# Layer 1's VectorE round reordered, with signs and slot offsets from the rank products, logits read in PSUM and epsilon folded into other steps

**Profile.** How to read it: one execution, slowest core, us unless ns; L and a number is a source line. 1 busy time by engine, 2 the same in 40 slices (tenths; PEclk the granted TensorE clock), 3 DMA queues, 4 the chain that set the end, 5 groups by cost and what they waited for, 6 DMA issues and landing times.

```text
span 379.9 us, 7615 instructions
## 1 busy us (share of the span) xinstructions
PE 263.6 (69%) x2100; PEld 194.2 (51%) x2100; DVE 239.9 (63%) x962; ACT 182.0 (48%) x507; POOL 155.9 (41%) x183
## 2 busy tenths in 40 slices
PE   2417539888876999778989768878788522999200
PEld 1305326665553887677878434545444211899200
DVE  6857837888887676765777468988887750011161
ACT  2122426666544666555678346555655220655050
POOL 8931000344444640335700477144435562145460
PEclk9857969999999999999999989999999855999855
DMA  5274994647593344325534436334453002211191
GB/s 131 57 126 102 203 237 118 192 147 214 149 267 127 100 116 105 103 65 146 149 91 117 119 84 201 99 113 118 119 154 111 31 30 69 64 36 35 60 262 44
DMA packets 70745, 45.74 MB, mean 120 GB/s; under 512 B 8801, under 2 KB 67182, under 8 KB 70704
## 3 DMA queue, kind: packets, MB, share of 16 engines
q1 hardware_dynamic: 66416, 37.62, 38.7%
q0 software_dynamic: 3584, 7.18, 6.3%
q10 hardware_dynamic: 704, 0.46, 0.5%
HBM read 21.93 MB, written 15.62 MB: 99 GB/s over the span
## 4 chain that ended last, share of the span: by engine, by line
PE 38%; DVE 32%; issue 8%; DMA 7%; SPq 6%; ACT 5%; POOL 2%; DVEq 0%; ACTq 0%; POOLq 0%
PE ps L759 8%; PE ps L768 7%; DVE mx L947 5%; PE ps L827 4%; PE ps L836 3%; SPq L413 3%; DVE x L955 3%; DVE xl L1153 3%; DVE st L960 2%; PE ps L749 2%; PE ps L565 2%; PE ps L668 1%; DMA qst<-ql 1%; DVE x L1122 1%; PE ps L583 1%
## 5 line engine op out<-in xcount | busy, mean ns | idle before, releaser
L1645 POOL DMA_INDIRECT xs<-xl,slot x32 | 32.1, 1002 | 62.2 <-DVE slot L1107 54.9
L1571 ACT ACTIVATE hT<-ps,b 128x128 f32<-128x128 f32 x124 | 38.7, 364 | 24.2 <-PE ps L759 24.0
L1672 POOL DMA_INDIRECT hT<-ys,yrow x32 | 32.2, 1007 | 40.8 <-DVE yb L1342 23.1
L1659 POOL DMA_INDIRECT xs<-xl,slot x32 | 31.6, 988 | 41.1 <-DVE slot L1111 33.8
L947 DVE TENSOR_REDUCE mx<-ps 128x8 bf16<-128x512 f32 x64 | 43.0, 681 | 7.9 <-PE ps L583 7.7
L1516 ACT ACTIVATE pT<-ps 128x512 f32<-128x512 f32 x64 | 37.1, 593 | 20.9 <-PE ps L618 20.1
L759 PE MATMUL ps<-xbT,w1b 128*128 128x128 f32 x248 | 40.0, 284 | 6.5 <-ACT xbT L1460 4.3
L768 PE MATMUL ps<-w,hT 128*128 x248 | 40.3, 285 | 0.6 <-ACT hT L1571 0.3
L759 PEld LDWEIGHTS ps<-xbT,w1b 128*128 128x128 f32 x248 | 32.7, 192 | 12.0 <-issue 5.8
L583 PE MATMUL ps<-kst,qst 128*128 128x128 bf16 x256 | 25.0, 230 | 15.3 <-DVE kst L875 7.4
L768 PEld LDWEIGHTS ps<-w,hT 128*128 128x128 f32 x248 | 32.5, 191 | 3.8 <-issue 3.2
(11 more groups left out here) (220 smaller groups left out, 611.0 us busy)
## 6 DMA issues: line engine op xcount, KB each, us to landing
w<-in_L_ffn_W SPq DMA_DIRECT2D x24, 256.0 KB
xb<-xs SPq DMA_DIRECT2D x62, 64.0 KB, 2.3
ys<-yb SPq DMA_DIRECT2D x14, 256.0 KB, 2.3
qst<-qh SPq DMA_DIRECT2D x48, 64.0 KB, 2.7
qst<-qm SPq DMA_DIRECT2D x32, 64.0 KB, 2.7
xs<-hT SPq DMA_DIRECT2D x4, 512.0 KB, 5.3
w<-in_L_ffn_W SPq DMA_DIRECT2D x16, 128.0 KB
ys<-hT SPq DMA_DIRECT2D x4, 512.0 KB, 6.1
```

Of the source, the lines that this page charges most:

```text
L1571: i = fn(m.h0[:, J % 2, g * P:(g + 1) * P], [PT_[0], PT_[1], PO][J % 3][:, g * P:(g + 1) * P], ACT.Relu, bias=m.b1_0[:, bass.ds(e, 1), g])
L1645: pool.indirect_dma_start(xs0[b // SPLIT], bass.IndirectOffsetOnAxis(ap=m.slot[:, 2 * b + t, k:k + 1], axis=0), m.xl[:, b % 2, 0, t, 0:D], ...
L1659: pool.indirect_dma_start(xs1, bass.IndirectOffsetOnAxis(ap=m.slot[:, 2 * b + t, k:k + 1], axis=0), xl[:, k, t, :], None, bounds_check=E1N ...
L1672: pool.indirect_dma_start(m.yl[:, b % 4, k, t, :], None, ys0[b // SPLIT], bass.IndirectOffsetOnAxis(ap=m.yrow[:, 2 * b + t, k:k + 1], axis=0),
```

**Timings so far.**

| | before |
|---|---|
| median of three runs | 385.14 us (383.43 to 389.31) |
| the profiled execution | 381.76 us, span 379.9 us |
| busy over the span | PE 263.6, VectorE (DVE) 239.9, ScalarE (ACT) 182.0, GpSimd (POOL) 155.9 us |
| chain that ended last, by engine | PE 38%, DVE 32%, issue 8%, DMA 7%, SPq 6%, ACT 5%, POOL 2% |
| layer 1's rounds, 238 to 306 us | DVE busy 55.4 of 68.0 us, PE 52.2, ACT 34.7, POOL 30.1 |
| full round, 259.35 to 270.26 us | DVE busy 9.91 of 10.91 us |
| last two rounds, 289.54 to 296.55 and 296.55 to 303.56 us | DVE busy 5.03 and 5.01 of 7.01 us each |

**Reference program.**

```python
x = x + _L0_xattn_ref(_layernorm(x), ctx, ...)
x = x + _L0_ffn_ref(_layernorm(x), ...)     # 16 experts, top 2
x = x + _L1_xattn_ref(_layernorm(x), ctx, ctx, masks, ...)
x = x + _L1_ffn_ref(x, ...)                 # 8 experts, top 2, capacity 256
...
def _layernorm(x, axis=-1, eps=1e-05):
    m = jnp.mean(x, axis=axis, keepdims=True)
    v = jnp.var(x, axis=axis, keepdims=True)
    return (x - m) / jnp.sqrt(v + eps)
...
# _L1_ffn_ref
vals, idx = jax.lax.top_k(jax.nn.softmax(xf @ Wg), 2)
for k in range(2):
    oh = jax.nn.one_hot(idx[:, k], E)
    pos = jnp.cumsum(oh, axis=0) - 1 + counts[None, :]
    keep = (oh == 1) & (pos < CAPACITY)
    ...
```

**Change tried.** The slot regions of layer 1 grow from 768 to 4,096 rows per expert, and no slot is pushed out of bounds any more; the rank products on PE use a positive triangle for first choices and a negative one for second choices, with the offset as a starting count, so that the product is the signed slot offset (eight small products for four). The three `sides` steps and a slot step are gone, the logits are read where PE left them, and epsilon is added inside ScalarE's logarithm and inside a Newton step. Layer 1's VectorE order is a new one: residual and its statistics come early, the Newton steps and `rows_out` ahead of the last maximum, ranks and slots behind it, and the returned rows are added a round earlier in two parts. ScalarE computes the guess earlier in layer 1's round, and copies the mask rows before it waits for the maxima.

```diff
-UP1 = 2 * CAP
-REG1 = 3 * CAP
+UP1 = TOK
+REG1 = 2 * TOK
...
                     mm(o[0], m.onesb[:], before, start=False, stop=True, skip_group_check=True)
                     mm(o[1], m.onesb[:], before, start=False, stop=True, skip_group_check=True).then_inc(sem.rank_ps, 1)
                     return
-                o = [PG[:, 64 + t * w:64 + (t + 1) * w] for t in range(QT)]
-                oh = [m.oh[:, 2 * b + t, :, 0:EN[L]] for t in range(QT)]
-                before = m.s2[:, (b + 2) % 3, :, 0:EN[L]] if b else m.s2z[:, :, 0:EN[L]]
-                mm(o[0], m.upper[:], oh[0], start=True, stop=False, skip_group_check=True)
-                mm(o[0], m.onesb[:], before, start=False, stop=True, skip_group_check=True)
-                mm(o[1], m.upper[:], oh[1], start=False, stop=False, skip_group_check=True)
-                mm(o[1], m.onesb[:], m.s1[:, n % 2, :, 0:EN[L]], start=False, stop=True, skip_group_check=True).then_inc(sem.rank_ps, 1)
+                for k, (before, ones) in enumerate(((m.upper, m.onesb), (m.lower, m.minus))):
+                    o = [PG[:, 64 + t * w + k * E1N:64 + t * w + (k + 1) * E1N] for t in range(QT)]
+                    s2 = m.s2[:, (b + 2) % 3, k, 0:E1N] if b else m.sign[:, k, :]
+                    mm(o[0], before[:], m.oh[:, 2 * b, k, 0:E1N], start=(k == 0), stop=False, skip_group_check=True)
+                    mm(o[0], ones[:], s2, start=False, stop=True, skip_group_check=True)
+                    mm(o[1], before[:], m.oh[:, 2 * b + 1, k, 0:E1N], start=False, stop=False, skip_group_check=True)
+                    i = mm(o[1], ones[:], m.s1[:, n % 2, k, 0:E1N], start=False, stop=True, skip_group_check=True)
+                i.then_inc(sem.rank_ps, 1)
 
             def counts(h):
...
             dve.memset(m.onesb[:], 1.0)
             dve.memset(m.rm[:], 0.0)
             dve.memset(m.s2z[:], 0.0)
+            dve.memset(m.minus[:], -1.0)
+            dve.memset(m.eps[:], EPS)
+            dve.memset(m.sign[:, 0, :], float(UP1 // P))
+            then(dve.memset(m.sign[:, 1, :], -float(UP1 // P)))
+            dve.memset(m.sign[0:1, 1, :], 1.0 - float(UP1 // P))
             dve.memset(m.sel[64:P, :, :], 0.0)
             dve.memset(m.kst[KR:P, :, :, :, :], 0.0).then_inc(sem.rows_ok, 1)
...
             def mean_variance(v, n):
                 for t in range(QT):
                     i = dve.bn_aggr(m.mv[:, v, n % 2, t, :], m.st[:, v, n % 2, t, :])
-                return mark(i)
+                i.then_inc(sem.var_ok, 1)
 
             at = {}
...
                 tt(m.att[:, n % 2, :, :, :], heads()[:, :, 0:16].rearrange("p g (h d) -> p g h d", h=2),
                    m.rec[:, n % 2, :, :].unsqueeze(3).broadcast_to([P, 16, 2, DH]), ALU.mult).then_inc(sem.att_ok, 1)
 
-            def logits(L, b):
-                E = EN[L]
-                dve.wait_ge(sem.lg_ps, B * L + b + 1)
-                lg, src = m.lg[:, 2 * b:2 * b + 2, 0:E], PG[:, 0:2 * E].rearrange("p (t e) -> p t e", t=QT)
-                at["logits"] = mark(copy(lg, src) if L else tt(lg, src, m.bgs[:].unsqueeze(1).broadcast_to([P, QT, E]), ALU.add))
+            def logits(b):
+                dve.wait_ge(sem.lg_ps, b + 1)
+                src = PG[:, 0:2 * E0N].rearrange("p (t e) -> p t e", t=QT)
+                at["logits"] = mark(tt(m.lg[:, 2 * b:2 * b + 2, :], src, m.bgs[:].unsqueeze(1).broadcast_to([P, QT, E0N]), ALU.add))
+
+            def routed(L, b, t):
+                return PG[:, t * E1N:(t + 1) * E1N] if L else m.lg[:, 2 * b + t, :]
 
             def largest(L, b):
-                need(at["logits"])
-                for t in range(2 * b, 2 * b + 2):
-                    j = dve.max(m.v8[:, t, :], m.lg[:, t, 0:EN[L]])
+                if L == 0:
+                    need(at["logits"])
+                else:
+                    dve.wait_ge(sem.lg_ps, B + b + 1)
+                for t in range(QT):
+                    j = dve.max(m.v8[:, 2 * b + t, :], routed(L, b, t))
                 at["largest"] = mark(j)
 
             def chosen(L, b):
                 need(at["largest"])
-                for t in range(2 * b, 2 * b + 2):
-                    j = dve.max_index(m.i8[:, t, :], m.v8[:, t, :], m.lg[:, t, 0:EN[L]])
+                for t in range(QT):
+                    j = dve.max_index(m.i8[:, 2 * b + t, :], m.v8[:, 2 * b + t, :], routed(L, b, t))
                 at["chosen"] = mark(j)
 
...
                     at["tally"] = mark(dve.tensor_reduce(m.four[:], m.oh[:, 2 * b:2 * b + 2, :, :].rearrange("p t k e -> p e (t k)"),
                                                          AX.X, ALU.add))
                 else:
-                    before = m.s2[:, (b + 2) % 3, :, 0:E] if b else m.s2z[:, :, 0:E]
+                    before = m.s2[:, (b + 2) % 3, :, 0:E] if b else m.sign[:]
                     need(at["hot"])
                     at["tally"] = mark(tt(m.s1[:, n % 2, :, 0:E], before, m.oh[:, 2 * b, :, 0:E], ALU.add))
...
                 dve.wait_ge(sem.own_ok, n + 1)
                 at["ranks"] = mark(dve.tensor_reduce(m.rk[:, 2 * b:2 * b + 2, :], m.rt[:, n % 2, :, :, 0:EN[L]], AX.X, ALU.add))
 
-            def sides(b, part):
-                n, rk = B + b, m.rk[:, 2 * b:2 * b + 2, :]
-                if part == 0:
-                    need(at["ranks"])
-                    ts(m.ro[:, n % 2], rk, float(CAP), float(SKIP), ALU.is_ge, ALU.mult)
-                    at["side"] = mark(tt(m.rb[:, n % 2], rk, m.side[:, 0, :, :], ALU.mult))
-                else:
-                    need(at["side"])
-                    at["side"] = mark(tt(m.rb[:, n % 2], m.rb[:, n % 2], m.side[:, 1, :, :], ALU.add))
-
             def slots(L, b):
-                n, tiles = B * L + b, slice(2 * b, 2 * b + 2)
-                dst, idx = m.slot[:, tiles, :], m.i8[:, tiles, 0:2]
-                if L == 0:
-                    need(at["ranks"])
-                    stt(dst, idx, float(REG0), m.rk[:, tiles, :], ALU.mult, ALU.add).then_inc(sem.slot_ok, 1)
-                else:
-                    need(at["side"])
-                    then(stt(m.slf[:, n % 2], idx, float(REG1), m.rb[:, n % 2], ALU.mult, ALU.add))
-                    tt(dst, m.slf[:, n % 2], m.ro[:, n % 2], ALU.add).then_inc(sem.slot_ok, 1)
+                tiles = slice(2 * b, 2 * b + 2)
+                need(at["ranks"])
+                stt(m.slot[:, tiles, :], m.i8[:, tiles, 0:2], float([REG0, REG1][L]), m.rk[:, tiles, :], ALU.mult,
+                    ALU.add).then_inc(sem.slot_ok, 1)
 
             def residual(L, b):
...
 
             def add_mean(L, b):
                 need(at["add"])
-                at["add mean"] = mean_variance(1, B * L + b)
-
-            def variance(L, i):
-                v, p = halves(i), (i + 3) % 2
-                need(max(at["add mean"] if on(i - 1) else 0, at["fresh mean"] if on(i + 3) else 0))
-                ts(m.ve[:, v, p, :], m.mv[:, v, p, :, 1], EPS, None, ALU.add).then_inc(sem.var_ok, 1)
+                mean_variance(1, B * L + b)
 
             def newton(L, i):
                 v, p = halves(i), (i + 3) % 2
-                ve, g, u, tv, r = (x[:, v, p, :] for x in (m.ve, m.g, m.u, m.t, m.rs))
+                g, u, tv, r = (x[:, v, p, :] for x in (m.g, m.u, m.t, m.rs))
                 dve.wait_ge(sem.guess_ok, 12 * L + i + 4)
-                then(tt(u, g, g, ALU.mult))
-                then(stt(tv, u, -0.5, ve, ALU.mult, ALU.mult))
+                then(stt(u, g, -0.5, g, ALU.mult, ALU.mult))
+                then(stt(tv, m.mv[:, v, p, :, 1], EPS, u, ALU.add, ALU.mult))
                 then(stt(r, tv, 1.5, g, ALU.add, ALU.mult))
 
...
```

The old order is kept for layer 0 alone (without `variance`, `sides`, and what was for L == 1). Layer 1's order is this:

```diff
+            def second_iteration(L, i):
+
+                done_, add, scored, query, fresh, then_fresh = i - 2, i - 1, i + 1, i + 2, i + 3, i + 4
+                if on(add):
+                    inverse_sums(1, add)
+                    divide(1, add)
+                if on(done_):
+                    largest(1, done_)
+                    chosen(1, done_)
+                if on(add):
+                    residual(1, add)
+                if on(scored):
+                    maximum(1, scored, 0)
+                if on(add):
+                    add_moments(1, add)
+                    add_mean(1, add)
+                if on(done_):
+                    one_hot(1, done_)
+                if on(scored):
+                    maximum(1, scored, 1)
+                if on(done_):
+                    tally(1, done_)
+                    running(1, done_)
+                if on(query):
+                    bias_query(query)
+                if on(then_fresh):
+                    add_rows(then_fresh, 0)
+                if on(query):
+                    rest_query(1, query)
+                if on(scored):
+                    maximum(1, scored, 2)
+                if i <= B:
+                    newton(1, i)
+                if on(query):
+                    low_query(1, query)
+                if on(add):
+                    rows_out(1, add)
```

(152 more changed lines are left out.)

**Forecast.** VectorE was taken to bound layer 1's full rounds, the sends its last two. From 385.14 us, -3 -1 +2.1 +0.5 -0.7 (shorter tail) -0.5, about -2.6, gave 382.5 us, range 377.5 to 387.0.

**Outcome.** Change in run time: +3.3%.

The changed kernel takes 398.57 us (median of four runs, 395.57 to 402.87) where the kernel before takes 384.69 (383.43 to 389.31): a ratio of 1.0331, 95% interval 1.0228 to 1.0433, slower by over 2%. (The ratio leaves out the run of 402.87 us, which is on record as a slow one, so it is a little under the quotient of the medians.) The profiled execution took 396.53 us over a span of 394.6, which is 14.7 us more than the span before.

A forecast was written before the change was run, and what follows sets the result against it.

The forecast's parts named there:

- VectorE sets the pace of a full round, with about 0.75 us of steps less: Layer 1's attention rounds: VectorE busy 9.9 of 10.9 us; six small instructions leave each round, about 0.75 us.
- the 1.85 us wait for the guess: Layer 1's first two rounds: this wait goes, for a gain of one more us.
- the waits for the high query part: Layer 1's rounds: the new order puts work into this 0.41 us wait.
- VectorE, done sooner, meets PE's transposes, and 0.6 us a round are left: Layer 1's first maximum: after waits for transposes and query copies, 0.6 us a round gained, 3 us over about five rounds.
- 0.3 us of dependent pairs: VectorE in layer 1's rounds: dependent steps now follow each other with nothing between them, costing 0.3 us.
- The drain loses 2.1 us, and 0.5 at the last sends: Layer 1's last rounds: rows wait for sends of the previous round's slots, plus 2.1 us; last sends queue, plus 0.5.
- a forecast of 8.05: Last two rounds: sends, rows, ranks and slots allow no round shorter than about 8.05 us, where they took 7.0.
- The strongest way to slower is the send loop in the full rounds, 389 us: Layer 1's full rounds: sends bind there too, query copies late, half a microsecond or more over eight rounds; no own chance.
- Layer 0 gains half a microsecond: Layer 0: loses its epsilon step, perhaps 0.5 us gained.

**Why the prediction was wrong.**

**The main cause.** The change made the kernel 13.9 us slower (398.57 against 384.69 us), and the largest part is a lower clock of PE in layer 1's rounds. The new VectorE order puts the Newton steps and the normalized rows between the third and the fourth maximum, and the reading of the ranks, which stood ahead of the fourth maximum, behind it. PE, which can go on only when both are done, stands idle there for up to 2.8 us a round (12.7 us in five rounds, where it stood for 2.9 in four). When it goes on, its granted clock is at the 1.2 GHz level for a part of the round in three of these rounds (means of 0.86 to 0.87), the values and the keep-warm products (products whose results nobody reads, there to keep PE busy) run slower (1.46 us for three keep-warm products against 0.82), and VectorE, with less left to do, waits 3.1 us for the transposed outputs that come last. With VectorE's order untouched and nine keep-warm products in another bank instead of two in the bank that the ranks are read from, PE stands idle there for 4.0 us instead of 12.7, the clock reads 1.00 in the first six rounds, and the kernel takes 391.45 us: 7.1 of the 13.9 us. A part of this comes from the bank, since two products in the other bank took 396.06 us, in runs from 390.8 to 399.5. That it is the clock and not the idle time by itself shows in the kernel with only the ranks read ahead of the fourth maximum: two neighbouring full rounds, behind idle stretches of 2.16 and 2.21 us, took 12.66 us at a mean clock of 0.87 and 10.71 us at 1.00.

The other 6.8 us lie in the drain, by the traces. With the nine products the full rounds are as long as before, but rounds five to seven are 5.4 us longer, the end behind the counts 2.4 us longer, and the stretch between them 1.0 us shorter. At the ends of these three rounds the rows wait 1.80, 1.08 and 2.33 us for the sends of slots written a round before.

The Trainium skill, "TensorE: Matmul & The Clock Gate", section "Part 1: The HAM clock gate", says that half rate is the default and that activity releases it. The nine products' trace agrees (1.00 where 0.87 stood), but the changed kernel also had a round with the same 2.8 us of idle time and 1.00. The Trainium skill, "PSUM — Partial Sum Buffer", section "PSUM bank collisions raise a hardware error", says to guard PSUM by bank and quadrant, in the simple version by bank, and not by address; the kernel's wait of PE for the ranks is of the simple kind, and no run here had PE write other columns of the bank beside the reading.

**VectorE sets the pace of a full round, with about 0.75 us of steps less.** Right as a count, wrong as a bound. The round without its new wait is 9.96 us, about 0.9 less than the 10.9 before; the 1.85 us wait for the guess went, and the waits for the high query part fell from 1.6 to 1.0 us in all. But even with the clock held at 1.00 by nine keep-warm products the full rounds take 10.7 to 11.0 us, since the reciprocals still wait 0.94 to 2.27 us for PE. From the rows to the next reciprocals the third round took 2.60 us before, 6.18 after and 3.98 with the nine products; from there to the next rows 8.31, 6.91 and 6.85. The saving was turned into a wait.

**VectorE, done sooner, meets PE's transposes, and 0.6 us a round are left.** This is the step that failed. The prediction took 0.75 us of steps and a 0.41 us wait out of a round, set 0.3 us of dependent pairs against them and kept 0.6 us of gain, which leaves about a quarter of a microsecond for VectorE's waiting for PE. The runs showed 3.1 us of it in the second and the third round, which became 2.2 us longer instead of 0.6 shorter, and 19.3 us over all rounds, where the kernel before showed 3.8. The path from the last maximum over PE's transposes, the values and ScalarE's copy to the transposed outputs took 5.0 us, from the maximum's end (263.86) to the reciprocals (268.85), with 1.9 us of VectorE's own work beside it. What the same change does to PE ahead of that path, idle time and then clock, had no term in the sum.

**The drain loses 2.1 us, and 0.5 at the last sends.** The mechanism was right: the rows of the last rounds wait for sends of slots written a round before (0.71 and 1.70 us in the last two), and the last two rounds take 9.06 and 8.47 us against a forecast of 8.05. It was undersized: they lose 3.5 us, in which VectorE's waits for PE (2.84 and 1.82 us) have a part, and the last slots' first send starts 2.84 us after them instead of 0.85, 2.0 us for the 0.5 forecast. It also left out round five, whose rows wait 1.80 us for a send once the nine products keep PE's clock up. With nine keep-warm products and the slots written ahead of the rows, the last two rounds take 8.29 and 7.34 us with no wait for a send at their ends, and the kernel takes 389.51 us, only 1.9 us less than with the nine products alone, since VectorE then waits up to 2.79 us for PE in these rounds.

**The strongest way to slower is the send loop in the full rounds, 389 us.** No: in the four full rounds no rows waited for a send. With the slots ahead of the rows alone the kernel still took 393.88 us.

**Layer 0 gains half a microsecond.** Not seen: the epsilon part alone, put into the kernel before, took 385.13 us, ratio 1.0006 (0.9967 to 1.0046), an interval too wide to show or exclude half a microsecond.

**What stays open.** With the nine products and the slots ahead of the rows the kernel is still 1% slower than before (389.51 us). Its full rounds of 11.2 to 11.7 us, up to 0.9 longer than before with the clock at 1.00, fit an order that leaves too little behind the last maximum, and its rounds five to seven are still 3.2 us longer than before; an order that puts the rows behind the last maximum again was not run. Nor was another order on PE: the values wait for nothing that the maximum gives (ScalarE's last copy of the weights that they read ended at 262.66 us in the changed kernel, 1.45 us before PE went on), but PE's own order puts them behind the transposes of the maxima. Why the clock fell behind some idle stretches and not behind others stays open too. The doubled rank products and the larger slot region had no run of their own.

**What to carry to other kernels.**

When steps of the busiest engine are put in a new order, ask of each partner engine which step releases it, how long it will stand idle until then, and what that idle stretch does to its clock. Here it ended only with the last of four maxima, so reading the bank's ranks earlier took no more than 2.1 of 12.7 us off it; that the last maximum is worth more early than the work put ahead of it is likely from this, but no run showed it. A step count bounds the gain only as long as the engine still has work while its last result makes its way round. And when the step that lets a buffer be emptied (slots) moves behind the step that fills it again (rows), the transfers of a whole round enter the loop, which shows first where rounds are shortest.

**What the runs showed of the hardware.**

Filling PE's idle stretch with seven more products that nobody reads was worth 4.6 us: 391.45 us against 396.06 with two products in the same place, though three of the six runs with two, at 390.8 to 394.8 us, came nearer to it. The clock fell in some rounds and not in others after alike idle stretches of 2 to 2.8 us, and the run times spread with it: 8.7 us between single runs with two products, 2.7 us with nine. In the changed kernel's second round the granted clock, read microsecond by microsecond, still showed 1.00 while PE stood idle (249 to 251 us), 0.50 from 252 to 254 us, when PE was at work again, and 1.00 from 255 us on: the idle stretch was paid for behind it.
